# GpSimd's row gathers of a graph attention layer get an explicit bound on the index

**Trace summary.** How to read it: one execution, slowest core, us unless ns; L and a number is a source line. 1 busy time by engine, 2 the same in 40 slices (tenths; PEclk the granted TensorE clock), 3 DMA queues, 4 the chain that set the end, 5 groups by cost and what they waited for, 6 DMA issues and landing times.

```text
span 6562.8 us, 114695 instructions
## 1 busy us (share of the span) xinstructions
PE 4314.9 (66%) x26255; PEld 3324.2 (51%) x26255; DVE 4214.0 (64%) x11349; ACT 3528.1 (54%) x9392; POOL 4736.8 (72%) x4997
## 2 busy tenths in 40 slices
PE   5777666776667667775675556666656656656665
PEld 4555555555555555554454545444444445445444
DVE  6777777777777777764566345655655655655647
ACT  2455555555555555554665246656656656556645
POOL 3777777777777777777775477777777777777773
PEclk6555565556555555555565555755765765765766
DMA  3222222222222222223221222222232232222222
GB/s 111 59 58 58 59 60 58 58 60 59 58 58 60 59 58 58 60 59 63 51 63 45 56 63 52 63 65 51 63 67 51 62 68 50 62 68 50 63 47 89
DMA packets 346999, 397.21 MB, mean 61 GB/s; under 512 B 194214, under 2 KB 256339, under 8 KB 345464
## 3 DMA queue, kind: packets, MB, share of 16 engines
q0 software_dynamic: 156000, 247.42, 18.9%
q1 hardware_dynamic: 187246, 139.52, 7.6%
q10 hardware_dynamic: 3250, 4.95, 0.2%
HBM read 330.66 MB, written 62.43 MB: 60 GB/s over the span
## 4 chain that ended last, share of the span: by engine, by line
POOL 70%; issue 23%; DVE 3%; PE 2%; SPq 1%; DMA 1%; POOLq 0%; ACT 0%; DVEq 0%; ACTq 0%
POOL big L741 70%; PE bank L1102 1%; DVE big L1835 1%; DVE z_col L1828 1%; PE bank L1167 0%; SPq L478 0%; DVE big L1853 0%; DMA arena<-in_dst_dram 0%; PE bank L1351 0%; SPq L496 0%; DVE big L1974 0%; DVE big L1969 0%; SPq L497 0%; SPq L491 0%; DMA arena<-table 0%
## 5 line engine op out<-in xcount | busy, mean ns | idle before, releaser
L741 POOL DMA_INDIRECT big<-table,c_idx x4875 | 4610.6, 946 | 1649.0 <-issue 1485.1
L855 ACT ACTIVATE side<-bank 64x512 bf16<-64x512 f32 (+1 forms) x1365 | 736.6, 540 | 1717.8 <-PE bank L1132 1561.6
L1167 PE MATMUL bank<-room,big 128*98 128x64 f32 x9750 | 1579.4, 336 | 1.1
L1167 PEld LDWEIGHTS bank<-room,big 128*98 128x98 f32 x9750 | 1481.2, 250 | 16.8
L843 ACT ACTIVATE big<-big,c_w 128x97 f32<-128x97 f32 x4875 | 1392.9, 365 | 0.1
L1132 PE MATMUL bank<-ident,room 128*64 128x128 f32 x4875 | 1196.5, 389 | 141.3 <-ACT side L855 76.9
L1538 DVE TENSOR_TENSOR arena<-bank,arena 125x500 f32 x979 | 663.3, 678 | 366.1 <-PE bank L1193 93.6
L1132 PEld LDWEIGHTS bank<-ident,room 128*64 128x64 f32 x4875 | 691.0, 158 | 333.7 <-issue 186.7
L1193 PE MATMUL bank<-arena 128*125 128x250 bf16 x1958 | 556.8, 402 | 418.6 <-DVE arena L1538 288.1
L1252 PE MATMUL bank<-ident,c_v 128*25 128x128 f32 x195 | 80.0, 410 | 1038.6 <-DVE c_v L1663 1038.6
L1661 DVE TENSOR_REDUCE c_own<-bank 128x50 f32<-128x150 f32 x195 | 61.1, 313 | 928.3 <-DMA big<-table,c_idx 898.4
(11 more groups left out here) (261 smaller groups left out, 5470.3 us busy)
## 6 DMA issues: line engine op xcount, KB each, us to landing
big<-table,c_idx POOLq DMA_INDIRECT x4875
counts_d<-arena SPq DMA_DIRECT2D x89, 488.3 KB
big<-table SPq DMA_DIRECT2D x150, 193.4 KB
arena<-counts_d SPq DMA_DIRECT2D x6, 3125.0 KB
a_win<-table SPq DMA_DIRECT2D x975, 0.5 KB
arena<-table SPq DMA_DIRECT2D x50, 193.4 KB
t_int<-dst_pad SPq DMA_DIRECT2D x576, 12.5 KB
table<-room ACTq DMA_DIRECT2D x25, 193.4 KB
```

Of the source, the lines that this page charges most:

```text
L741: pool.indirect_dma_start(rows[:, r, t, :], None, table, bass.IndirectOffsetOnAxis(ap=c_idx[:, r, t:t + 1], axis=0)).then_inc(ring["gather ...
L855: act.activation(onehot_t[0:W, k % TURN_BUFS, 0:n * P], psX[0:W, 0:n * P], ACT.Copy).then_inc(s["onehot_copied"], 1)
L1167: last = pe.matmul(bank_sum[PAIR[r]][0:SUMS, k * W:(k + 1) * W], rows[:, r, t, 0:SUMS], onehot[:, r, t, :], start=(t % GT == 0), stop=(t % ...
```

**Starting point.**

| | us |
|---|---|
| median of 3 runs | 6,565.83 |
| the profiled execution: its own time | 6,565.01 |
| its span in the profile | 6,562.8 |
| PE busy | 4,314.9 (66%) |
| VectorE (DVE) busy | 4,214.0 (64%) |
| ScalarE (ACT) busy | 3,528.1 (54%) |
| GpSimd (POOL) busy | 4,736.8 (72%) |

**Task.**

```python
def _gat_conv(x, src, dst, W, a_src, a_dst, b, n_nodes):
    h = x @ W.T
    alpha_s = h @ a_src
    alpha_d = h @ a_dst
    e = _leaky(alpha_s[src] + alpha_d[dst], 0.2)
    m = segment_max(e, dst); ex = exp(e - m[dst]); z = segment_sum(ex, dst)
    msg = h[src] * (ex / z[dst])[:, None]      # h[src]: one row for each edge
    return segment_sum(msg, dst) + b
```

**Change tried.** The gathers of the path taken pass two more arguments: a register that holds the last node's number, 12,499, loaded once ahead of the loops, and the mode in which an index above it is no error. The register exists before the change too, for the scatter of `general`. All indices here are between 0 and 12,499; the table has 64 rows more than there are nodes.

```diff
             last_node = pool.to_reg(N - 1)
...
                     for t in range(CT):
                         pool.indirect_dma_start(rows[:, r, t, :], None, table,
-                                                bass.IndirectOffsetOnAxis(ap=c_idx[:, r, t:t + 1], axis=0)).then_inc(ring["gathered"][r], 16)
+                                                bass.IndirectOffsetOnAxis(ap=c_idx[:, r, t:t + 1], axis=0), bounds_check=last_node, oob_is_err=False).then_inc(ring["gathered"][r], 16)
```

**Outcome.** Change in run time: +4.1%.

The kernel became slower: 6,838.23 us (median of 4 runs, 6,837.9 to 6,838.66) against 6,567.03 us for the kernel before beside it, a ratio of 1.0413 with a 95% interval of 1.04 to 1.0425. The profiled execution has a span of 6,836.8 us. It holds 114,695 instructions, exactly as many as before.

A forecast was written before the change was run, and what follows sets the result against it. The prediction took GpSimd's 4,875 back-to-back gathers to bound the kernel. Saving 0.06 us a gather, 290 us, from 6,566 gave 6,276 us; with a little returned to other waits it said 6,290 us, range 6,130 to 6,700.

The forecast's parts named there:

- GpSimd's stream of gathers sets the end: GpSimd, 4,875 gathers at a 1.25 us period make 6,090 of 6,563 us; 10 ns a gather are 49 us, absorbed by no wait.
- GpSimd does nothing but gather between 112 and 6,400 us: GpSimd's timeline: between 112 and 6400 us it was said to do one thing, issue 4,875 gathers.
- the gap of 0.30 us between gathers holds register instructions: Before each GpSimd gather: some 0.24 us of sequencer work; loading the bound once saves 0.06 us a call, 290 us.
- the busy part stays at 0.94 us: Each gather on GpSimd: its busy time was to stay at 0.94 us, with the saving only in the gap.
- a call without a bound looks at no bound: Rival, each gather: comparing 128 indices lengthens busy time from 0.94 to about 1.00 us, kernel 6,860 us; chance of slower 0.30.
- nothing in the gather's data changes: The gathers' data: the same 128 rows and the same indices, all inside the table; only the bound moves.

**Why the prediction was wrong, and which of its alternatives came true.**

**Main cause.** Giving a gather a bound makes GpSimd's own instruction longer. Its median went from 944 to 997 ns and its mean from 946 to 1,001 ns, 4,875 gathers gained 271.7 us of busy time, and the kernel lost 271.2 us, 4.13% (interval 4.0 to 4.25%). That the bound does it and not the other argument is shown: with the bound alone and errors kept, a gather took 1,010 ns and the kernel 6,889.73 us against 6,569.65; with the mode without error alone a gather took 947 ns and the kernel 6,570.06 us, the same within 0.11%.

**That GpSimd's stream of gathers sets the end, so that a change per gather is paid 4,875 times: right.** The chain still lies on GpSimd for 70%, its busy sum and the kernel's time grew by the same amount to within a microsecond, and VectorE's wait for the gathers took up 266.7 us. Nothing gave any of it back. That GpSimd does nothing but gather between 112 and 6,400 us was read a little too widely, since it issues none for about 190 us between the layers; the sum goes by the number of gathers and isn't touched by this.

**That the gap of 0.30 us between gathers holds register instructions, one of which loads a default bound in each call and could be saved for 290 us in all: wrong, and this is the step that failed.** The gap is 0.30 us before, after, with either argument alone and with gathers of half the size. In the order of the program the 25 gathers of a chunk follow each other with no instruction between them, in both kernels, and the number of instructions, register instructions included, is 114,695 in both. So there was no load to save. The gap was read as work because two memsets stand 0.06 us apart; but the spacing of memsets says nothing of what a gather needs between two calls. The forecast of 6,290 us stood on this alone.

The trace before could have told. GpSimd's sequencer, which runs its register, wait and branch instructions (POOLq in the profile), has instructions in only 193 of the 4,873 gaps between gathers, about one gap a chunk, and the median gap is 0.305 us with them and without. It also runs ahead: the last instruction in front of a chunk's gathers, line 739, starts 11 or 12 gathers before the chunk's first one in 192 of the 195 chunks. Its line in the kernel before, with the first and the last start in us at the end:

```profile
L739 POOLq EVENT_SEMAPHORE  x195: 17/17/43, 110.8 to 6351.1; - x195
```

The last gather of all starts at 6,396.4 us. It is the 25th of its chunk, so the chunk's first started at about 6,396.4 - 24 x 1.25 = 6,366.4 us, 15 us after this instruction.

**That the busy part stays at 0.94 us: wrong.** It is where all of the change went: 0.944 us became 0.997 us, which the forecast had put at nothing.

**That a call without a bound looks at no bound, so that the comparison is added and lengthens a gather to about 1.00 us and the kernel to 6,860 us: this alternative came true.** A gather has 0.997 us and the kernel 6,838 us. The mechanism had been named, but the larger chance went to the forecast on a guess at what an empty gap contains, and the stated range ended at 6,700 us, short of this alternative's own time. Nothing measured stood behind its 0.06 us a gather either, so that it came so near the measured 0.053 us is luck. That the added work is a comparison of indices isn't seen directly; what is shown is that it grows with them: the bound adds 35 ns to a gather of 64 rows and 53 ns to one of 128. Part of it is thus paid for the call and part for its indices, if the price is a line through these two sizes.

**That nothing in the gather's data changes: right.** The software queue moved the same 156,000 packets and 247.42 MB, and took 18.3% of the DMA engines' longer span. With the mode without error alone it took 16.9% instead of 18.9% while the kernel's time stayed, so the time doesn't follow the queue's. The Trainium skill, in "DMA: Bandwidth & Descriptors", section "SWDGE vs HWDGE vs iDMA", says that for a DMA issued by GpSimd software on that engine computes the descriptors. This case fits that: an option of the DMA was paid in GpSimd's busy time, 53 ns a call, and not in the queue's.

The same page of the Trainium skill, in its section "Anatomy of one DMA — SWDGE (gpsimd) path", holds the cost of making descriptors to be small, so that many can be emitted before it shows. The runs agree on the size: 64 more rows in a gather cost 944 - 907 = 37 ns of 944. The bound's 53 ns show when a cost as small counts, namely where the call is made 4,875 times in a row on the engine that sets the end.

**What to carry to other kernels.**

On an engine that issues gathers back to back, price every optional argument of the call by the busy time of one call times the number of calls; here 53 ns became 271 us. Leave the bound off where the indices are known to be in range; where one is needed, the mode without error was the cheaper by 13 ns a call. And an unexplained gap between instructions is no saving until the order of the program, or the sequencer's own lines in the trace, show an instruction in it.

**What the runs showed that wasn't expected.**

- A bounded gather that keeps the error costs more (1,010 ns) than one that doesn't (997 ns), while without a bound the mode makes no difference that can be measured (947 against 944 ns; 6,570.06 against 6,569.65 us).
- Halving the gathers hardly made one cheaper: 907 ns for 64 rows and 944 ns for 128, each with a gap of 0.30 us and with 32 packets a call on the queue (312,000 for 9,750 gathers, 156,000 for 4,875). The kernel with half gathers took 12,269.46 us, nearly double.
- What fills the gap stays open. It is 0.305 us in the median whether the sequencer ran an instruction inside it or not, and in all six kernels.
